# Expert output stores issued by SyncE, and rows of x asked for ahead of the first layer norm store

## The diff under test

The store of an expert unit moves from ScalarE's program to SyncE's, with the wait for its two copies. The eight loads of u and L for phases 2 and 3 are placed between those stores. In the first stage SyncE asks for rows 0 to 6, then the first half of xr, row 7, the second half, and rows 8 to 11, before the first store; rows 12 to 15 keep their place. No other transfer and no computation is changed.

```diff
-    def load_uL(s, ph):
+    def load_uL(s, ph, gs=range(4)):
...
-        for g in range(4):
+        for g in gs:
...
+        def load_xn(s, lo, hi):
+            for k in range(lo, hi):
+                if k >= 7:
+                    s.wait_ge(S("xn_act"), k - 6)
+                s.dma_start(out=s_xn[k % 7], in_=x_own[k * 128:(k + 1) * 128, :]).then_inc(S(f"x_in{k % 7}"), 16)
+
+        def load_xc(s, q):
+            for h in range(2):
+                s.dma_start(out=s_xc[q][:, :, h * 256:(h + 1) * 256],
+                            in_=din["xr0"][(2 * q + h) * 128:(2 * q + h + 1) * 128, :].rearrange(
+                                "p (c t) -> p c t", c=8)).then_inc(S(f"xc_in{q}"), 16)
...
-                if what == "ST":
-                    for k in range(4 * i, 4 * i + 4):
-                        if k >= 7:
-                            s.wait_ge(S("xn_act"), k - 6)
-                        s.dma_start(out=s_xn[k % 7], in_=x_own[k * 128:(k + 1) * 128, :]).then_inc(S(f"x_in{k % 7}"), 16)
-                    if i == 0:
-                        for q in range(2):
-                            for h in range(2):
-                                s.dma_start(out=s_xc[q][:, :, h * 256:(h + 1) * 256],
-                                            in_=din["xr0"][(2 * q + h) * 128:(2 * q + h + 1) * 128, :].rearrange(
-                                                "p (c t) -> p c t", c=8)).then_inc(S(f"xc_in{q}"), 16)
+                if what == "ST" and i == 0:
+                    load_xn(s, 0, 7)
+                    load_xc(s, 0)
+                    load_xn(s, 7, 8)
+                    load_xc(s, 1)
+                    load_xn(s, 8, 12)
+                elif what == "ST" and i == 3:
+                    load_xn(s, 12, 16)
...
+    LATE = 2
+    step_of = {unit_at(r): r for r in range(NU) if unit_at(r) is not None}
...
         @block.sync
         def _(s):
-            for ph in range(2, 4):
-                load_uL(s, ph)
+            uL_at = {step_of[64 * ph - 3 + g] - 3: (ph, g) for ph in range(LATE, 4) for g in range(4)}
+            for q in range(NU):
+                s.wait_ge(S("eo_act"), 2 * (q + 1))
+                s.dma_start(out=out_all[q * 128:(q + 1) * 128, :], in_=s_eout[q % 3]).then_inc(S(f"eo_out{q % 3}"), 16)
+                if q in uL_at:
+                    ph, g = uL_at[q]
+                    load_uL(s, ph, [g])
+            for p in range(3):
+                s.wait_ge(S(f"eo_out{p}"), 16 * len(range(p, NU, 3)))
...
                         a.copy(s_eout[q % 3][:, d * 512:(d + 1) * 512], EO[d][:, :]).then_inc(S("eo_act"), 1)
-                    a.wait_ge(S("eo_act"), 2 * (q + 1))
-                    a.dma_start(out=out_all[q * 128:(q + 1) * 128, :], in_=s_eout[q % 3]).then_inc(S(f"eo_out{q % 3}"), 16)
...
-            for p in range(3):
-                a.wait_ge(S(f"eo_out{p}"), 16 * len(range(p, NU, 3)))
```

## What the kernel has to compute

```python
xn = layernorm(x)                                 # x: (8, 2048, 1024)
x = x + attn(xn) + ffn(xn)

# attn: rmsnorm, a selective scan (16 states per channel), causal attention
xr = rmsnorm(xn); v = silu(xr @ v_w.T)
h_t = exp(dt_t * A) * h_{t-1} + (dt_t * u_t) * B_t;  y_t = h_t . C_t + u_t * D_p     # u = xr
base = silu(y) @ mx_w.T + mx_b                    # -> u, z, r, hx
attn = xn + sigmoid(u) * (silu(hx + softmax(q k.T + bias) v * r @ h_w.T) - xn)

# ffn: 64 experts, top 8 of softmax(xn @ gate_w), capacity 512 each, plus shared experts
out_e = (silu(buf_e @ gate) * (buf_e @ up)) @ down
ffn = sum_k w_k * out_e[e_k, slot_k] + shared(xn) * sigmoid(xn @ shared_gate_w)
```

## The kernel as it stood

| | |
|---|---|
| median of 3 runs | 3334.36 us (3295.73 to 3380.95) |
| profiled execution | 3282.38 us, its span 3280.6 us (slowest core, core 1) |
| spans of the cores | 3077.2 to 3280.6 us |
| PE / DVE / ACT / POOL busy | 63% / 66% / 53% / 27% |
| stores to out_all | 256 issues, 256 KB each, 7.9 us to landing (median) |
| loads of expert gate and up weights | 64 issues, 24.1 us to landing (median) |

### One profiled run, no edit

One profiled execution on the slowest core, in us unless ns is written; L12 is line 12 of the kernel. 1 busy time (PEld: TensorE's weight loads), 2 busy tenths in 40 slices (PEclk: granted clock), 3 DMA queues, 4 the chain that ended last, 5 costly groups with the idle time before them and its releaser, 6 DMA issues. The chain is left out here.

```text
span 3280.6 us, 36661 instructions; the slowest of 8 cores (3077.2 to 3280.6 us)
## 1 busy us (share of the span) xinstructions
PE 2053.6 (63%) x13728; PEld 1201.8 (37%) x13791; DVE 2166.4 (66%) x2821; ACT 1740.1 (53%) x2266; POOL 871.9 (27%) x792
## 2 busy tenths in 40 slices
PE   2146643679776665656456666655676673389998
PEld 2123321224333444444334444433454452134443
DVE  3362255798995786877577778776888884444443
ACT  3142223453543676766476777776787774133331
POOL 0001103461602232323123223331322312033232
PEclk9567767899998887887687888887888886699999
DMA  7869968995937899999999999999999996555543
GB/s 180 203 164 179 200 145 112 47 55 141 47 70 183 166 189 185 188 190 190 193 173 189 187 191 194 189 207 189 191 194 195 188 189 179 162 154 175 164 149 116
DMA packets 268578, 541.28 MB, mean 165 GB/s; under 512 B 36442, under 2 KB 57690, under 8 KB 267874
## 3 DMA queue, kind: packets, MB, share of 16 engines
q0 software_dynamic: 154496, 331.27, 65.3%
q1 hardware_dynamic: 60786, 110.14, 11.2%
q10 hardware_dynamic: 53120, 97.54, 8.8%
HBM read 724.99 MB, written 126.29 MB: 259 GB/s over the span
## 5 line engine op out<-in xcount | busy, mean ns | idle before, releaser
L1160 PE MATMUL sco<-ar 128*128 128x0 bf16 (+1 forms) x4096 | 594.0, 310 | 488.2 <-DMA ar<-egu_w 411.4
L1160 PEld LDWEIGHTS sco<-ar 128*128 128x128 bf16 x4096 | 449.7, 111 | 602.2 <-issue 391.7
L1058 POOL DMA_INDIRECT ar<-xn_own_d,ar x252 | 349.2, 1386 | 95.0 <-issue 68.1
L1206 ACT CAST ar<-pb 128x512 bf16<-128x512 f32 x512 | 287.7, 602 | 158.9 <-PE pb L1175 158.0
L1175 PE MATMUL pb<-ar 128*128 128x0 bf16 (+1 forms) x2048 | 346.9, 306 | 29.7 <-DVE ar L1101 26.2
L838 DVE TENSOR_TENSOR ar<-ar 128x1024 f32<-128x1024 f32 x256 | 312.0, 1219 | 74.2 <-ACT ar L808 73.7
L1101 DVE TENSOR_TENSOR ar<-ar,sco 128x512 bf16<-128x512 f32 x256 | 174.5, 682 | 273.9 <-issue 138.7
L1121 POOL DMA_DIRECT2D ar<-edown_w x64 | 50.4, 788 | 1101.8 <-PE pb L1175 1089.9
L1078 ACT COPY ar<-pb 128x1024 bf16<-128x1024 bf16 x256 | 259.2, 1012 | 125.7 <-ACT ar L1206 99.0
L852 DVE TENSOR_TENSOR ar<-ar 128x1024 f32<-128x1024 f32 x256 | 313.6, 1225 | 8.8
L856 DVE TENSOR_TENSOR ar<-ar 128x1024 f32<-128x1024 f32 x256 | 313.6, 1225 | 4.4
(11 more groups left out here) (222 smaller groups left out, 2888.5 us busy)
## 6 DMA issues: line engine op xcount, KB each, us to landing
ar<-egu_w POOLq DMA_DIRECT2D x64, 2048.0 KB, 24.1
ar<-edown_w POOLq DMA_DIRECT2D x64, 1024.0 KB, 14.7
out_all<-ar ACTq DMA_DIRECT2D x256, 256.0 KB, 7.9
ar<-xr POOLq DMA_DIRECT2D x64, 512.0 KB, 13.3
ar<-x_own SPq DMA_DIRECT2D x32, 512.0 KB, 9.0
ar<-sgu_w POOLq DMA_DIRECT2D x32, 512.0 KB, 19.7
ar<-tw_bf ACTq DMA_DIRECT2D x36, 256.0 KB, 2.9
tw_bf<-tail_w POOLq DMA_DIRECT2D x33, 256.0 KB, 15.7
```

The source lines that it names most:

```text
L1058: g.indirect_dma_start(s_braw[ex % 2][:, sb, :], None, xn_own_d, IndirectOffsetOnAxis(s_gtT[:, gc:gc + 1], 0), bounds_check=last, oob_is_e ...
L1160: mm = t.matmul(out, s_wg[ex % 2][:, h, m * 512 + ic * 128:m * 512 + (ic + 1) * 128], rows, start=(h == 0), stop=(h == 7))
L1206: a.copy(s_eout[q % 3][:, d * 512:(d + 1) * 512], EO[d][:, :]).then_inc(S("eo_act"), 1)
```

## Forecast, written ahead of the run

The prediction took VectorE's waits for late rows of x to limit the first stage, and full DMA engines with TensorE waiting for weights the expert stage. 3334 - 27 - 20 + 3 gave 3290 us, range 3220 to 3345.

## Timing with the edit

New time over old: 0.9932, so faster.

The kernel after takes 3291.64 us (median of 20 runs, 3270.12 to 3435.92); the kernel before, in 20 runs, 3322.68 us (3286.17 to 3401.51). The ratio is 0.9932, with a 95% interval of 0.9903 to 0.9961: 0.7% or 23 us less. It compares fast runs only, while the two medians, which are 31 us apart, take in every run.

A forecast was written before the change was run, and what follows sets the result against it.

The forecast's parts named there:

- 27 us from earlier loads of x in the first stage: First stage: VectorE waits less for rows of x; 32 us on the path less perhaps 5 returned, 27 us saved.
- 20 us from ScalarE's freed time in the expert stage: Expert stage: most freed time becomes longer waits for weights, but parts between those waits may shorten, 20 us saved.
- 3 us for later loads of u and L: Expert stage: loads of the scan's next phase stand behind stores on SyncE and may cost 3 us.
- 10 of the 22 us ahead of the second group: First stage, second group of row statistics: row 7 still follows half of xr, so 10 of 22 us are saved.
- 22 of the 30 us ahead of the third: First stage, third group: rows 8 to 11 go ahead of the store but transfers compete; about 22 of 30 us saved.
- 5 us given back: First stage: of 32 us saved on the path, perhaps 5 return as a longer wait for xr or the store.
- 180 us that the forecast put on the store and the wait before it: Expert stage: ScalarE loses one issue per unit and its copy wait, some 180 us of one engine over about 256 units.
- the strongest way to a slower kernel: Expert stage: eight L waits each hold all engines some 7 us, nothing gained in front; about 3390 us, no separate chance.

## Looking back

### Why the prediction was right in its range and wrong in one term

The sum was 27 us from earlier loads of x in the first stage, 20 us from ScalarE's freed time in the expert stage, minus 3 us for later loads of u and L: 44 us, or 3290 us. The measured gain is 23 us (ratio 0.9932, 0.9903 to 0.9961), about half of that. That the median of 3291.64 us lies so near the forecast is luck: the gain was taken 21 us too large, and the base of three runs, 3334.36 us, was 12 us above the 3322.68 us of twenty.

**The main cause is the first stage.** With nothing but the new order of the loads there, the kernel took 0.9917 of the time before (0.987 to 0.9965); with nothing but the store moved, 1.0046 (0.9998 to 1.0094). The first of them is a gain of 28 us, with an interval of 12 to 44. The last layer norm store is issued at 185.3 instead of 212.4 us (mean of cores 2 to 7), and the expert stage starts at 968.0 instead of 995.5 us. On these cores nothing between absorbs it, and the 27 us are those of the term. On cores 0 and 1, which set the time, the last layer norm is 20 and 23 us earlier, and what the next stage keeps of it cannot be read from one execution, as the length of that stage changes there by up to 79 us from one profile to another.

**Its parts were off, and offset each other.** VectorE waits for rows of x ahead of each group of row statistics. The forecast was 10 of the 22 us ahead of the second group, 22 of the 30 us ahead of the third, and 5 us given back. On core 1 the third group's wait vanished whole (30.0 to 0). The second gave less: its layer norm starts at 57.2 instead of 64.1 us, 7 us earlier, because row 7 stands behind half of xr, whose two issues keep SyncE's queue for 19.5 us (on core 0). So the third group starts 35 us earlier, but the fourth, whose rows kept their place behind a store, only 25: its wait grew from 28.8 to 34.5 us. The last step of the last layer norm starts at 185.2 instead of 208.5 us, 23 us earlier. On core 0 the three marks are 33, 20 and 20 us earlier. So some 12 us were given back behind the third group, and not 5.

**The term that failed: 20 us from ScalarE.** "The parts between those waits may still get shorter: I take 20 us." On cores 2 to 7 they got shorter: TensorE waited 92 instead of 173 us for ScalarE's copies of the gathered rows on core 4. But it waited 435 instead of 363 us for expert weights, and the stage took 1632.0 against 1626.3 us. Part of that rise lies between the executions and not in the store: on one chip, the mean of these cores was 411 us with the store on ScalarE and 465 with it on SyncE, 54 us more, while the wait for the copies fell by 81 and the stage grew by 17 us. And on cores 0 and 1, which set the time, the wait that shrank was hardly there: TensorE's transposes had waited only 1.4 and 3.6 us for those copies, and its wait for weights did not rise (333 to 315 and 395 to 389 us). The DMA engines were full before and stayed full (share 1.02 in 1500 to 2000 us of both), with the same bytes. Moving an issue from one engine to another moves no byte: the stores to out_all went from one hardware queue to the other (11.2% and 8.8% of the engines' time before, 17.2% and 2.7% after). The Trainium skill, "DMA: Bandwidth & Descriptors", section Rules for kernel authors, says that DMAs spread over engines run on the same 16 DMA engines and that this "only saves sequencer issue time"; the trace agrees. With half of the expert weights left out, the same change shortened the stage from 1533.6 to 1508.1 us, and from 1592.3 to 1568.3 us on cores 0 and 1, in one execution of each kernel. That is what the change is worth there once TensorE hardly waits for weights: some 25 us, of the 180 us that the forecast put on the store and the wait before it.

**The term that was probably too small: 3 us for late loads.** The forecast named as the strongest way to a slower kernel that ScalarE would be held up for the scan's L tiles (3390 us). That mechanism did occur. On core 4 ScalarE waited 61.5 us for L, seven times, where it had not waited before, and VectorE 51.6 instead of 15.3 us at the phase changes; on cores 0 and 1 it was 61 us, and 90 instead of 14 and 16 us. The price was far from the 100 us that stood there. With the store moved alone the kernel took 1.0046 of the time before; with each load placed one store earlier, 1.0009, and the expert stage on cores 2 to 7 1634.7 instead of 1658.4 us, in one execution each on two chips. By the difference the late loads cost about 12 us, but the two intervals overlap. In the whole change the same edit brought ScalarE's wait for L down to 24.3 us and left the time at 0.9939 (0.9899 to 0.998) of the time before, no better than 0.9932. So a cost of the late loads is shown in the waits, made likely by the length of the stage on cores 2 to 7, and not shown in the time of the whole kernel. Whether the slowest cores, 0 and 1, pay it in time stays open: their stage took 1759 us with the store alone, 1734 with it and each load one store earlier, 1742 with the whole change and each load one store earlier, but 1766 us with the store left on ScalarE and no late loads.

The loads are late because a queue issues in the order of its program: the load for phase 2 stood behind the wait for a store's two copies. The Trainium skill, "DMA: Bandwidth & Descriptors", section Anatomy of one DMA — SWDGE (gpsimd) path, follows a transfer issued by GpSimd, and in it says of the DMA engines in general that they do not wait on semaphores: any such wait happens on the issuing sequencer before dispatch. That agrees with the trace of SyncE's queue on core 4, in which u and L are issued 0.4 and 1.1 us behind the store at 1510.1 us, and again 0.4 and 1.3 us behind the one at 1520.5.

### What to carry to other kernels

A queue that mixes loads with stores gives every load the wait of the store ahead of it. Put loads whose buffers are free, or come free early, ahead of the first store: here that alone brought the time to 0.9917 of that before. Before time is taken off an engine, look at what it would let run: where the DMA share is above 1 and another engine already waits for weights, most of the freed time can become more of that wait. Read this on the cores that set the time: here the wait that was to shrink was 173 us on core 4 and 3.6 us on core 1. And when a store moves to a queue that also carries loads with a deadline, place each load ahead of the store that it used to be free of.

### What the runs showed of the hardware

The core with the higher clock is not the faster one here. In 1050 to 2600 us of the kernel before, core 1 and then core 4:

```profile
1050.00:2600.00 1550.00, 945.10 (x7552) 674.44 (x7609) 1186.45 (x1017) 1109.98 (x1453) 441.76 (x379) 0.81 1.02 189
```

```profile
1050.00:2600.00 1550.00, 651.14 (x8121) 431.84 (x8241) 1273.68 (x1084) 1189.42 (x1570) 482.01 (x396) 0.58 1.03 182
```

Core 4 had a granted clock of 0.58 and did more work in the stretch than core 1 at 0.81 (8121 matrix multiplications against 7552), and its expert stage took 1619 us against 1726. In this program core 0 or core 1 was the slowest in every run listed, and both had a higher clock than the other six; why was not tried. With half of the weight bytes the stage was 131 us shorter on cores 0 and 1 (1592.3 against 1723.1 us) and 93 us shorter on the others (1533.6 against 1626.3), in one execution each, which were not taken together. That suggests that cores 0 and 1 lose more to the transfers, but they stayed 59 us longer.
